# Expert blocks: who empties the output banks, who adds the residual rows, and two raw weight buffers

### Which function is being tuned?

```python
probs = jax.nn.softmax(x @ router_w + router_b, axis=-1)
_, top2 = jax.lax.top_k(probs, 2)
out = jnp.zeros_like(x)
for e in range(e_total):
    member = (top2 == e).any(-1)
    w_tok = jnp.where(member, probs[..., e], 0.0)
    ...
    q, k, v = (xg @ wq[e] + bq[e]), (xg @ wk[e] + bk[e]), (xg @ wv[e] + bv[e])   # 16 heads of 32
    att = jax.nn.softmax(jnp.where(validg, q @ k.T * sm_scale, -1e9), axis=-1)
    y = (att @ v).reshape(b, s, d) @ wo[e] + bo[e]
    out = out.at[bidx, order].add(wg[..., None] * y)
return x + out
```

### What does the change do?

ScalarE now empties the output bank: early in the next quarter it writes the bank, scaled by each row's weight, to `y` and frees the bank. VectorE only adds the weighted output bias to the gathered rows, at other places in its order, and GpSimd adds those rows to `y` before it stores them. Two raw buffers take turns for the weights, each loaded as soon as the previous split out of it is done; the value weight is split at the end of the first quarter, where it was in the third, and the key weight moves to the third. In the fourth quarter ScalarE copies the first turned block of input rows, and so lets VectorE split it, ahead of the last of four exponentials. GpSimd's order of work is rearranged to match, the buffer of zeros goes, and the output bias has one buffer instead of two.

```diff
-        w32 = sb("e_w32", [P, C, D])
+        raw = [sb(f"e_raw{k}", [P, C, D]) for k in range(2)]
...
+    RAW = {QQ: 0, VQ: 1, OQ: 0, KQ: 1}
...
+                load_w_behind(e, OQ, split_of(LAST - 1, OQ) if last else split_of(s, QQ))
...
-                    load_w(en, VQ, split_of(s, OQ))
...
+                    load_w_behind(e2, KQ, split_of(s, VQ))
...
+                    load_w_behind(e2, QQ, split_of(s, OQ))
...
+                    load_w_behind(e2, VQ, split_of(s, KQ))
...
+                m = s * SUP + j
                 need(pool, s_k_free[bank], u + 1)
+                need(pool, s_xb, m + 1)
+                nc.gpsimd.tensor_tensor(y[j % 2][:], y[j % 2][:], x[j % 2][:], ALU.add).then_inc(s_y, 1)
+                need(pool, s_y, m + 1)
...
+                def result(j):
+                    ps_, pj, pb = back(s, j, b, 2)
+
+                    use_of = use(ps_, ("o", (pj + 1) % SUP)) if pj < SUP - 1 else use(ps_ + 1, ("o", 0))
+                    rows_out(ps_, pj, pb, use_of)
+
+                if not first:
+                    result(0)
+                    output_lo(s * SUP - 1)
+                if not last:
+                    w_lo(split_of(s, QQ), QQ)
+                    w_lo(split_of(s, VQ), VQ)
+                if not first:
+                    result(1)
+                output_lo(s * SUP)
+                w_lo(split_of(s, OQ), OQ)
+                if first:
+                    pool.wait_ge(s_zero_out, 32)
+                rows_in(s, 0, b)
+                rows_in(s, 1, b)
+                output_lo(s * SUP + 1)
+                result(2)
+                rows_in(s, 2, b)
+                if not (last or near):
+                    w_lo(split_of(s, KQ), KQ)
+                result(3)
+                rows_in(s, 3, b)
+                output_lo(s * SUP + 2)
...
+            def result(s, j, b, use_of):
+
+                bank, u = use_of
+                need(act, s_k[bank], u + 1)
+                need(act, s_wt, 2 * s + 2)
+                need(act, s_y_out[j % 2], 16 * (2 * s + j // 2))
+                nc.scalar.activation(y[j % 2][:], bank_k[bank][:], ACT.Copy, scale=wt[b][:, j:j + 1])\
+                    .then_inc(s_k_free[bank], 1)
...
-                    def next_weight(k):
-                        if j == 0 and not last:
-                            next_w(s, QQ, use(s - 1, ("q", 3)), k)
-                        elif j == 1:
-                            next_w(s, OQ, use(s, ("o", 0)), k)
-                        elif j == 2 and not last:
-                            next_w(s, VQ, use(s - 1, ("v", 3)), k)
-                        elif j == 3 and not last and not near:
-                            next_w(s, KQ, use(s, ("k", 3)), k)
+                    def next_weight(m, k):
+                        if m == OQ or m in (QQ, VQ) and not last or m == KQ and not (last or near):
+                            next_w(s, m, k)
                     turned(s, j, 0)
                     if j > 0:
                         output_hi(s, j - 1, None if first and j == 1 else use(s, ("o", j - 1)))
                     elif not first:
                         output_hi(s - 1, SUP - 1, use(s - 1, ("o", SUP - 1)))
+                    if j >= 2:
+                        result(s, j - 2, b, use(s, ("o", j - 1)))
+                    elif not first:
+                        result(s - 1, SUP - 2 + j, 1 - b, use(s, ("o", 0)) if j else use(s - 1, ("o", SUP - 1)))
+                    elif j == 1:
+                        bank, u = use(s, ("o", 0))
+                        act.wait_ge(s_k[bank], u + 1)
+                        act.sem_inc(s_k_free[bank], 1)
                     if j == 0 and not last:
                         take(0)
                         turned(s, j, 1)
                     else:
                         turned(s, j, 1)
+                        if j == 1:
+                            next_weight(OQ, 0)
                         take(0)
                     turned(s, j, 2)
-                    next_weight(0)
+                    if j == 0:
+                        next_weight(QQ, 0)
+                    elif j == 1:
+                        next_weight(OQ, 1)
+                    elif j == 2:
+                        next_weight(KQ, 0)
                     take(1)
-                    next_weight(1)
+                    if j == 0:
+                        next_weight(QQ, 1)
+                    inputs = j == SUP - 1 and not last and not near
+                    if inputs:
+                        exps(m + 1, range(HG - 1))
+                        take(2)
+                        rows_hi(n + 1, 0, at_t(s, T_X[0]), use(s, ("v", 3)))
+                        exps(m + 1, range(HG - 1, HG))
+                        for c in range(1, C):
+                            rows_hi(n + 1, c, at_t(s, T_X[c]) if c < 3 else at_o(s, O_X), use(s, ("v", 3)))
+                        return
                     if not (last and j == SUP - 1):
                         exps(m + 1)
                     take(2)
-                    if j == SUP - 1 and not last and not near:
-                        for c in range(C):
-                            rows_hi(n + 1, c, at_t(s, T_X[c]) if c < 3 else at_o(s, O_X), use(s, ("v", 3)))
+                    if j == 0:
+                        for k in range(2):
+                            next_weight(VQ, k)
+                    elif j == 2:
+                        next_weight(KQ, 1)
...
-            def residual(s, j, b, use_of):
-
-                m = s * SUP + j
-                bank, u = use_of
-                need(dve, s_k[bank], u + 1)
-                need(dve, s_xb, m + 1)
-                need(dve, s_y_out[j % 2], 16 * (2 * s + j // 2))
-                nc.vector.scalar_tensor_tensor(out=y[j % 2][:], in0=bank_k[bank][:], scalar=wt[b][:, j:j + 1],
-                                               in1=x[j % 2][:], op0=ALU.mult, op1=ALU.add).then_inc(s_k_free[bank], 1)
...
+                        add_bias(ps_, pj, pb)
...
                     else:
                         output(s, j, b)
+                        if j == 2:
+                            add_bias(s, 0, b)
...
-                    if j < SUP - 1:
-                        finish()
+                    if j == 2 or j == 0 and not first:
+                        add_bias(ps_, pj, pb)
```

More of the change, by code:

```diff
@@ L1534, in split_of @@
     def split_of(s, m):
-        k = {QQ: 1, OQ: 2, VQ: 3, KQ: 4}[m]
+        k = {QQ: 1, VQ: 2, OQ: 3, KQ: 4}[m]
         if isinstance(s, int) and s == LAST:
@@ L1546, in moe_phase @@
         bias_v = [sb(f"e_bias_v{b}", [P, C]) for b in range(2)]
-        bo = [sb(f"e_bo{b}", [P, D]) for b in range(2)]
+        bo = sb("e_bo", [P, D])
         xr = sb("e_xr", [P, SUP, D])
@@ L1578, in moe_phase @@
         edge = sb("e_edge", [P, 2])
-        zero = sb("e_zero", [HALO, D])
         ei = sb("e_ei", [1, SUPS], I32)
-        w_first = {KQ: w32[:], QQ: ex[:].rearrange("p r g n -> p (r g n)").rearrange("p (c d) -> p c d", c=C),
-                   VQ: pt[:].rearrange("p r g n -> p (r g n)").rearrange("p (c d) -> p c d", c=C)}
         bank_s = [ps(f"e_bank_s{r}") for r in range(HG)]
@@ L1594, in moe_phase @@
         s_zero_out = sem("e_s_zero_out")
-        s_w_first = {m: sem(f"e_s_w_first{m}") for m in (KQ, QQ, VQ)}
-        s_w_in = sem("e_s_w_in")
+        s_w_in = [sem(f"e_s_w_in{m}") for m in range(4)]
         s_w_hi = sem("e_s_w_hi")
@@ L1599, in moe_phase @@
         s_bqk_in = sem("e_s_bqk_in")
+        s_bo_in = sem("e_s_bo_in")
         s_set_in = [sem(f"e_s_set_in{b}") for b in range(2)]
@@ L1626, in moe_phase @@
         s_xb = sem("e_s_xb")
+        s_y = sem("e_s_y")
         s_y_out = [sem(f"e_s_y_out{b}") for b in range(2)]
@@ L1652, in expert, with load_w, load_w_behind, load_bo @@
                 return sp.value_load(ei[0:1, bass.ds(n, 1)], min_val=0, max_val=EXPERTS - 1)
-            def load_w(e, m, q):
-                need(sp, s_w_split, 2 * q)
-                sp.dma_start(w32[:], w_d[e, m]).then_inc(s_w_in, 16)
+            def load_w(e, m):
+                sp.dma_start(raw[RAW[m]][:], w_d[e, m]).then_inc(s_w_in[m], 16)
+            def load_w_behind(e, m, split):
+                need(sp, s_w_split, 2 * split)
+                load_w(e, m)
+            def load_bo(e):
+                sp.dma_start(bo[:], bo_d[e].broadcast_to([P, D])).then_inc(s_bo_in, 16)
             def load_rows(n):
@@ L1674, in load_set @@
                 sp.dma_start(bias_v[b][:], bias_d[e][:, 2, :]).then_inc(s_set_in[b], 16)
-                sp.dma_start(bo[b][:], bo_d[e].broadcast_to([P, D])).then_inc(s_set_in[b], 16)
             def load_bias_qk(e):
@@ L1704, in _ @@
             e0 = expert(0)
[L1705 to L1708, removed]
+            load_w(e0, KQ)
+            load_bias_qk(e0)
+            load_w(e0, QQ)
             load_codes(0)
             load_set(e0, 0, 0)
-            sp.wait_ge(s_const, 3)
-            sp.dma_start(v_d[0:HALO], zero[:]).then_inc(s_zero_out, 16)
```

(133 more changed lines are left out.)

### What did one profiled run look like?

The page is one execution under the profiler, slowest core; times in us unless marked ns, Lnnn a source line. Parts: engine busy times, 40 slices in busy tenths (PEclk is TensorE's granted clock), DMA queues, the critical chain, the costliest instruction groups (busy, mean ns, idle before and its releaser), DMA issues. The chain is left out here.

```text
span 3755.8 us, 102545 instructions
## 1 busy us (share of the span) xinstructions
PE 3277.4 (87%) x37447; PEld 2568.4 (68%) x37447; DVE 2013.8 (54%) x3828; ACT 1526.8 (41%) x3044; POOL 1099.8 (29%) x935
## 2 busy tenths in 40 slices
PE   8579999999999956999973499888889888898997
PEld 6457777777777745777763377776667777776775
DVE  5135454544545455455451166666666665665665
ACT  3244544544445423333310244444444444444442
POOL 1012222222222211121124433333433433333342
PEclk9789999999999977999965699999999999999998
DMA  4542121221211146122123444443333343344431
GB/s 157 218 144 60 52 61 57 60 60 52 64 60 55 56 157 241 69 82 77 46 97 129 159 139 137 127 149 119 114 127 124 126 147 122 122 135 126 149 114 53
DMA packets 263322, 407.74 MB, mean 109 GB/s; under 512 B 85859, under 2 KB 151524, under 8 KB 248422
## 3 DMA queue, kind: packets, MB, share of 16 engines
q1 hardware_dynamic: 226982, 288.95, 24.1%
q10 hardware_dynamic: 18752, 63.25, 4.4%
q0 software_dynamic: 17280, 51.41, 3.7%
HBM read 288.48 MB, written 121.32 MB: 109 GB/s over the span
## 5 line engine op out<-in xcount | busy, mean ns | idle before, releaser
L1865 PE MATMUL e_bank_k<-e_xt,e_w 128*128 128x512 f32 x1824 | 517.1, 423 | 77.7 <-DVE e_y L2359 45.2
L1865 PEld LDWEIGHTS e_bank_k<-e_xt,e_w 128*128 128x128 f32 x1824 | 336.4, 197 | 162.4 <-issue 95.2
L627 PE MATMUL c_bank_k<-c_cth,c_wk 128*128 128x512 f32 x1536 | 415.2, 412 | 0.8 <-DVE c_vend L920 0.8
L627 PE MATMUL c_bank_k<-c_wv,c_cth 128*128 128x512 f32 x1536 | 413.4, 410 | 0.0
L1794 POOL TENSOR_TENSOR e_w<-e_w,e_w 128x1024 fp32r<-128x1024 f32 x148 | 352.4, 2387 | 147.8 <-ACT e_w L2105 147.8
L788 ACT ACTIVATE c_probs<-c_bank_s,c_negmax 128x257 f32<-128x257 f32 x512 | 236.9, 473 | 288.1 <-DVE c_negmax L874 240.2
L868 DVE COPY c_v<-c_bank_k 128x512 f32<-128x512 f32 x256 | 177.2, 692 | 293.0 <-PE c_bank_k L627 291.1
L627 PEld LDWEIGHTS c_bank_k<-c_cth,c_wk 128*128 128x128 f32 x1536 | 271.1, 189 | 82.7 <-issue 26.3
L627 PEld LDWEIGHTS c_bank_k<-c_wv,c_cth 128*128 128x128 f32 x1536 | 269.4, 188 | 80.4 <-issue 26.0
L1810 POOL DMA_INDIRECT out<-e_y,e_put x76 | 77.9, 1025 | 829.0 <-DVE e_y L2359 702.6
L2155 ACT ACTIVATE e_ex<-e_ex 128x512 f32<-128x512 f32 x304 | 187.5, 629 | 271.5 <-DVE e_ex L2311 271.5
(11 more groups left out here) (246 smaller groups left out, 5788.0 us busy)
## 6 DMA issues: line engine op xcount, KB each, us to landing
e_w<-w SPq DMA_DIRECT2D x74, 1024.0 KB, 5.2
e_vw<-values_scratch SPq DMA_DIRECT2D x152, 256.0 KB, 3.7
c_ct<-ctx_t SPq DMA_DIRECT2D x128, 256.0 KB
rows_scratch<-c_pad ACTq DMA_DIRECT2D x4, 5168.0 KB, 21.0
e_xr<-rows_scratch SPq DMA_DIRECT2D x19, 1024.0 KB, 7.1
values_scratch<-e_vs SPq DMA_DIRECT2D x76, 256.0 KB, 2.2
xn_scratch<-n_xt ACTq DMA_DIRECT2D x16, 1024.0 KB, 5.9
a_xn<-xn_scratch ACTq DMA_DIRECT2D x16, 1024.0 KB
```

The lines of the kernel that those rows point to most:

```text
L627: last = nc.tensor.matmul(bank_k[k][:], lhs, rhs, start=(c == 0 and q == 0), stop=(c == CC - 1 and q == 2))
L1865: last = nc.tensor.matmul(bank_k[bank][:], lhs, rhs, start=(c == 0 and q == 0), stop=(c == C - 1 and q == 2))
```

### What were the times without the change?

| what | before |
|---|---|
| median of three runs | 3754.14 us (3747.13 to 3758.15) |
| profiled execution: its time, its span | 3757.51 us, 3755.8 us |
| TensorE busy over the span | 3277.4 us (87%) |
| VectorE, ScalarE, GpSimd busy | 2013.8, 1526.8, 1099.8 us |
| TensorE busy in 2400 to 3600 us (expert blocks) | 1060.58 of 1200 us, mean granted clock 0.96 |
| VectorE, ScalarE, GpSimd busy in that stretch | 755.24, 507.98, 449.38 us |

### What did the forecast say?

TensorE was taken as the bound in the expert blocks. Savings of 106 us, less 22 us of stall from ScalarE's new work and 22 us set aside, gave a net gain of 62 us: 3692 us, range 3655 to 3738 us.

### Did it help?

Faster: a run takes 2.9% less time than it did.

The kernel after takes 3645.76 us in the median (3642.72 to 3646.57), 0.9712 of the kernel before (95% interval 0.9693 to 0.9732), or 108 us less. It is faster, as forecast, but by more than the range of 3655 to 3738 us allowed. A fourth run of the kernel before, taken with these, needed 5295.33 us and is left out as a slow one.

The account below looks back on a forecast made before the run.

Parts of the forecast that it names:

- The bank's wait: Expert blocks: TensorE's wait for the second output bank, freed by VectorE's last instruction of a quarter; all 59.7 us counted saved.
- slowed matmuls: Third quarter, after the bank wait: six matmuls take 2.13 us instead of 1.65; 33 times some 0.48 us, 16 us saved.
- the earlier splits: Weight splits done earlier in the expert blocks: some 10 of the 13.7 us that TensorE waits for them saved.
- The row split: First row split moved ahead of an exponential: about half of TensorE's 41.1 us wait for it saved, 20 us.
- The value weight's split ahead of a quarter's first copy: End of the first quarter: ScalarE's new work stalls TensorE an estimated 1.2 us in 18 blocks, a cost of 22 us.
- Another 22 us: An estimated cost set aside for waits that appear behind the removed ones, with no place named.
- The strongest way to slower: GpSimd's stores wait for VectorE, attention low parts queue: 2.2 us late in 76 quarters, near 3837 us; slower 0.10 overall.

### Why was the prediction right in direction and wrong in size?

- **Main cause.** Most of the 108 us come from the new order of weights, loads and GpSimd's work with the earlier row split, not from the new way of emptying the bank. With VectorE emptying the bank as before and everything else changed, the kernel took 3656.2 us, 98 us less than before. With the bank handed to ScalarE and nothing else changed it took 3717.4 us, 42 us less. The two gains do not add up, because both parts remove the same wait: with either one, the time from the second quarter's scores to the third's falls from 388 to 322 us over all blocks.
- **The bank's wait.** The prediction counted 59.7 us of waiting and 16 us of slowed matmuls for handing the bank to ScalarE. The wait did go (59.7 to 1.3 us), and the reading that gathered rows cause it was right: when VectorE freed the bank ahead of the gathered rows, in the kernel before, that wait went too (3694.8 us). But without the new weight order handing the bank to ScalarE returned 42 us and freeing it earlier on VectorE about 60 us, not the 76 us counted, since TensorE then stood 46 to 51 us for the value weight, whose split came in the same quarter (14.4 us before). And it needed no new engine. With VectorE emptying the bank in the new order, the gathered rows landed in 4.2 us in the median where they took 7.4 us before, and VectorE no longer waited for them (49.0 us before; all from 2500 to 3500 us). In the finished kernel they land little sooner (6.1 us), but nothing waits for them. The slowed matmuls were not this part's either: from 2210 us to the end TensorE's busy time fell from 1364.5 to 1332.5 us (granted clock 0.95 and 0.97 on the mean, so mostly at the upper of its two levels), twice the 16 us, but only to 1361.9 us (0.94) with the bank part alone.
- **What the bank part is worth at the end.** In the finished kernel only some 10 us hang on it, and that is a net. Against the kernel with VectorE emptying the bank, it is 39 us shorter from the third quarter's scores to the fourth's, and 28 us longer around the row turns, where VectorE's bias add now stands beside GpSimd's split of the key weight.
- **The weights.** This is the step that failed: the earlier splits were put at 10 us, from the 13.7 us that TensorE waited for them. Taking the 33 us that the row split was worth in the finished kernel off the 98, the new order is worth some 65 us (an estimate, since the two were not run apart in the kernel before). It takes the value weight's wait away, and it brings the gathered rows in time for VectorE: with VectorE still emptying the bank, the time from the second quarter's scores to the third's alone fell by 66 us (388 to 322). The prediction booked that wait to the bank part alone.
- **What rows of waits did not show.** Such a row names only the last releaser. It did not show that a 128x16 multiply of VectorE took 2.6 us in the median, up to 4 us, because GpSimd was subtracting; moving that multiply and three small instructions behind it in the kernel before made it 0.165 us and saved about 30 us. The new order does not free it by itself: with VectorE emptying the bank it still took 1.96 us on the mean. In the finished kernel it is 0.165 us, and GpSimd then stands in wait of VectorE's bias add.
- **The row split.** ScalarE's first copy of the row turns, moved ahead of an exponential, was forecast to save 20 us. The wait for the split fell little, from 32.7 to 25.6 us (2210 us to the end), yet putting the copy back cost 33 us. What the finished kernel still waits comes largely from VectorE being late, by a bias add of 4.5 us beside GpSimd's key split: with that split moved ahead the wait was 5.9 us and the kernel took 3626.6 us, 19 us less again.
- **The costs.** The value weight's split ahead of a quarter's first copy was put at 22 us; from the first quarter's scores to the second's the kernel lost 20 us, and TensorE's wait for those copies rose by 13 us (9.3 to 22.5 us), so this term was about right. Another 22 us were set aside for new waits: some 10 us showed at the start and the end of the expert blocks, and the 19 us of the key split's place belong here too.
- **The strongest way to slower** was GpSimd falling behind with the low parts of the attention outputs, for some 83 us over the time before. It did not happen: TensorE waited 7.3 us for these in all, against 4.1 us before.
- **Left open:** how much of the new order's share belongs to the second raw buffer by itself and how much to the order of loads and of GpSimd's work.

### What carries over to other kernels?

Before a wait is booked to the engine that ends it, look at what that engine stood for, and ask whether another part of the change ends the same wait; such gains overlap, and one of them uncovers the next wait in the row. Read VectorE's instructions for sizes that do not fit their time: a tiny one of some microseconds beside GpSimd arithmetic is a collision, and reordering either engine was worth 30 and 19 us here. Look at where small gathers stand among bulk loads: in the kernel before, the 30 gathers issued within 6 us behind a 1 MB load landed in 8.4 us in the median, the 38 far from any in 3.4 us. No run moved a gather alone to test this.

### What did the runs show of the hardware?

VectorE instructions with two tensor inputs in SBUF stood still while GpSimd subtracted: the 128x16 multiply took 0.165 us alone and up to 3.97 us beside it. A bias add took 4.5 us where 0.74 us is usual; it started inside the first of two subtractions back to back and ended behind the second. VectorE's reductions and adds that read PSUM kept their 0.69 us under a pair of subtractions of 4.75 us. The Trainium skill, "SBUF — State Buffer", section "Who interferes with whom", says that a VectorE instruction with two SBUF inputs contends with a GpSimd instruction that reads SBUF, and that the later one blocks. The trace agrees that these instructions are the ones held, but not on how long: the bias add was held through the second subtraction as well, which began after it, and so was the multiply of 3.03 us. A 128x2 instruction with one tensor and two per-row scalars in SBUF was held too, for 2.3 us in 5 of 18 blocks of the kernel before (0.28 us otherwise). In the profile such a block counts as busy time of the blocked engine, and no row of waits shows it.
